# Reciprocal square roots by logarithm, exponential and one Newton step

## The edit

The reciprocal root was twelve steps on VectorE: the added epsilon, a shift, an integer guess and three Newton steps of three operations. Now ScalarE computes exp(-0.5 ln v) into y and VectorE makes one Newton step of three operations. For the pixels ScalarE does so in the token function behind the first round's squares (for the first clip, ahead of its taps); for the tokens behind the last round's squares. VectorE's queue waits for both results, and the loop's step count falls from 122 to 86.

```diff
+            def rstd(y, v, s, eps=0.0):
+                nc.scalar.activation(y, v, ACT.Ln, bias=eps).then_inc(s_ln, 1)
+                ln_steps[0] += 1
+                act.wait_ge(s_ln, ln_steps[0] + ln_steps[1])
+                nc.scalar.activation(y, y, ACT.Exp, scale=-0.5).then_inc(s, 1)
+
+            def taps_rstd_guess(n):
+                act.wait_ge(s_v1, n + 1)
+                rstd(y1[:], var1[:], s_r1)
...
                     if r:
                         squares(n, b, r - 1)
+                    if r == 1 and more:
+                        taps_rstd_guess(n + 1)
                     if r == NR // 2 and more:
                         taps_exp(n + 1)
                 squares(n, b, NR - 1)
+                act.wait_ge(s_sq2, done(n))
+                rstd(y2[b][:], var2[b][:], s_r2, eps_t[0:P2, :])
...
             centre_kept(0, 0)
+            taps_rstd_guess(0)
             taps_exp(0)
...
-            def rsqrt(v, y, u, eps):
-                did(TS(v, v, eps, None, ALU.add))
...
-                did(TS(y.bitcast(I32), v.bitcast(I32), 1, None, ALU.logical_shift_right))
...
-                did(TS(y.bitcast(I32), y.bitcast(I32), -1.0, float(MAGIC), ALU.mult, ALU.add))
...
-                for _ in range(3):
+            def newton(v, y, u):
+                for _ in range(1):
                     did(TT(u, y, y, ALU.mult))
...
-                then(nc.vector.tensor_copy(var1[:], ps_l[:, :, HK:HK + 1].rearrange("p j o -> p (j o)")))
-                through(rsqrt(var1[:], y1[:], u1[:], LN_C_EPS))
+                TS(var1[:], ps_l[:, :, HK:HK + 1].rearrange("p j o -> p (j o)"), LN_C_EPS, None, ALU.add).then_inc(s_v1, 1)
+                dve.wait_ge(s_r1, n + 1)
+                through(newton(var1[:], y1[:], u1[:]))
...
                 dve.wait_ge(s_sq2, done(n))
-                yield from rsqrt(var2[b][:], y2[:], u2[:], LN_T_EPS)
+                dve.wait_ge(s_r2, n + 1)
+                did(TS(var2[b][:], var2[b][:], LN_T_EPS, None, ALU.add))
+                yield
+                settle()
+                yield from newton(var2[b][:], y2[b][:], u2[:])
```

More of the change, by code:

```diff
@@ L149, in metaformer @@
         y1 = sb("y1", [P1, J1])
+        eps_t = sb("eps_t", [C, 1])
         u1 = sb("u1", [P1, J1])
@@ L160, in metaformer @@
         var2 = [sb(f"var2{b}", [P2, J2]) for b in range(2)]
-        y2 = sb("y2", [P2, J2])
+        y2 = [sb(f"y2{b}", [P2, J2]) for b in range(2)]
         u2 = sb("u2", [P2, J2])
@@ L232, in metaformer @@
         s_ones, s_pad = sem("ones_set"), sem("pad_set")
+        s_v1, s_r1, s_r2 = sem("pixel_variance"), sem("pixel_rstd"), sem("token_rstd")
         s_rt, s_rtc = sem("router_centred"), sem("router_kept")
@@ L245, in metaformer @@
         s_rk, s_rkr, s_idx, s_sc = sem("ranks"), sem("ranks_read"), sem("rows_ready"), [sem(f"scattered{b}") for b in range(2)]
+        s_ln = sem("rstd_logs")
         s_dve, s_acc, s_tab, s_padw = sem("dve_step"), sem("taps_summed"), sem("table"), sem("pads_out")
@@ L340, in _ @@
             nc.gpsimd.memset(meancol[:], 1.0 / C).then_inc(s_ones, 1)
+            nc.gpsimd.memset(eps_t[:], LN_T_EPS).then_inc(s_ones, 1)
             nc.gpsimd.memset(ones2[:], 1.0).then_inc(s_ones, 1)
@@ L488, in second_rows @@
                 nc.scalar.copy(r16[:, :, 1, 0:2 * C], r16[:, :, 0, 0:2 * C]).then_inc(s_rowc, 1)
+            ln_steps = [0, 0]
+            act.wait_ge(s_ones, 4)
             centre_kept(0, 0)
+            taps_rstd_guess(0)
             taps_exp(0)
@@ L512, in clip @@
                     tokens(n + 1, 1 - b, more > 1)
-            pipeline(act, clip)
+            pre = list(ln_steps)
+            LNS = 4
+            with act.Fori(0, CLIPS // 2 - 1) as it:
+                ln_steps[0], ln_steps[1] = pre[0], it * LNS
+                for b in range(2):
+                    clip(it * 2 + b, b, 2)
+            assert ln_steps[0] - pre[0] == LNS, ln_steps
+            ln_steps[1] = 0
+            for b in range(2):
+                clip(CLIPS - 2 + b, b, 1 - b)
             def gelu(i, k):
@@ L539, in _ @@
             pe.wait_ge(s_cst, 48)
-            pe.wait_ge(s_ones, 3)
+            pe.wait_ge(s_ones, 4)
             nc.tensor.matmul(ps[:, 0, 0:E], centre[:, 0:C], router[:], start=True, stop=True).then_inc(s_rt, 1)
@@ L744, in _ @@
             TT, TS, STT, RED = nc.vector.tensor_tensor, nc.vector.tensor_scalar, nc.vector.scalar_tensor_tensor, nc.vector.tensor_reduce
-            def rsqrt(v, y, u, eps):
-                did(TS(v, v, eps, None, ALU.add))
-                yield
-                settle()
-                did(TS(y.bitcast(I32), v.bitcast(I32), 1, None, ALU.logical_shift_right))
-                yield
-                settle()
-                did(TS(y.bitcast(I32), y.bitcast(I32), -1.0, float(MAGIC), ALU.mult, ALU.add))
-                yield
-                settle()
-                for _ in range(3):
+            def newton(v, y, u):
+                for _ in range(1):
                     did(TT(u, y, y, ALU.mult))
@@ L846, in route @@
                 dve.wait_ge(s_sq2, done(n))
-                yield from rsqrt(var2[b][:], y2[:], u2[:], LN_T_EPS)
-                yb2 = y2[:].rearrange("p (j o) -> p j o", o=1)
+                dve.wait_ge(s_r2, n + 1)
[3 more added lines that the diff above has]
+                yield from newton(var2[b][:], y2[b][:], u2[:])
+                yb2 = y2[b][:].rearrange("p (j o) -> p j o", o=1)
                 dve.wait_ge(s_hi, n + CREDIT)
@@ L997, in _ @@
             convolve(0, 0, iter(()))
-            PER = 122
+            PER = 122 - 36
             pre = step[1]
```

## The program it belongs to

```python
# x: (32, 128, 14, 14) float32; the 32 images are 4 clips of 8 frames
def _ln_c(v, eps=1e-06):                       # over the 128 channels of a pixel
    m = jnp.mean(v, axis=1, keepdims=True); s = jnp.var(v, axis=1, keepdims=True)
    return (v - m) / jnp.sqrt(s + eps)
def _ln_t(v, eps=1e-05):                       # over the 128 channels of a token
    m = jnp.mean(v, axis=-1, keepdims=True); s = jnp.var(v, axis=-1, keepdims=True)
    return (v - m) / jnp.sqrt(s + eps)

# _L0_conv_ref: 20 logits a pixel (4 heads x 5 taps), softmax over the taps,
# then a causal sum over 5 frames with these weights
# _L0_ffn_ref: softmax over 8 experts, top 2, gelu MLP 128 -> 512 -> 128 of each
x = x + _L0_conv_ref(_ln_c(x), L0_conv_W_weight)
t = _to_tokens(x)
t = t + _L0_ffn_ref(_ln_t(t), L0_ffn_Wr, L0_ffn_W1, L0_ffn_W2)
x = _from_tokens(t, x)
```

## Baseline

| what | value |
|---|---|
| device time, median of three | 488.09 us (487.94 to 489.11) |
| profiled execution | 486.44 us, span 484.6 us |
| busy TensorE / VectorE / ScalarE / GpSimd | 323.6 / 323.8 / 188.5 / 271.0 us |
| mean granted TensorE clock | 0.798 of full speed |
| chain that ended last, by engine | PE 36%, POOL 21%, DVE 15%, issue 13%, DMA 7%, ACT 2% |
| largest line of the chain | POOL slot_rows L357, 17% |

### Profiler output for the unedited kernel

How to read it: one execution, slowest core, us unless ns; L and a number is a source line. 1 busy time by engine, 2 the same in 40 slices (tenths; PEclk the granted TensorE clock), 3 DMA queues, 4 the chain that set the end, 5 groups by cost and what they waited for, 6 DMA issues and landing times.

```text
span 484.6 us, 9415 instructions
## 1 busy us (share of the span) xinstructions
PE 323.6 (67%) x2925; PEld 265.0 (55%) x2926; DVE 323.8 (67%) x617; ACT 188.5 (39%) x353; POOL 271.0 (56%) x245
## 2 busy tenths in 40 slices
PE   2737944588589833614840576899999999994252
PEld 1633634247437710513830455789898989894242
DVE  0383598688868899877750323678777778783373
ACT  1202933541743452435420221556565656563000
POOL 5000291000677578777777777777777777776000
PEclk9999999665655665556885977999999999999555
DMA  8900000200311111141412222333333323230999
GB/s 225 305 0 2 0 0 1 68 0 0 102 43 39 32 43 34 44 117 55 129 44 60 68 58 63 93 88 94 92 87 87 85 79 87 77 87 7 240 290 259
DMA packets 50317, 39.76 MB, mean 82 GB/s; under 512 B 6431, under 2 KB 44877, under 8 KB 50299
## 3 DMA queue, kind: packets, MB, share of 16 engines
q1 hardware_dynamic: 39840, 21.85, 18.2%
q0 software_dynamic: 7488, 13.10, 8.9%
q10 hardware_dynamic: 2971, 4.60, 3.2%
HBM read 22.17 MB, written 18.27 MB: 83 GB/s over the span
## 4 chain that ended last, share of the span: by engine, by line
PE 36%; POOL 21%; DVE 15%; issue 13%; DMA 7%; SPq 4%; ACT 2%; POOLq 1%; DVEq 0%; ACTq 0%
POOL slot_rows L357 17%; DVE acc L837 4%; POOL expert_rows L385 4%; PE ps L551 4%; PE ps L675 4%; PE ps L676 4%; PE ps L677 4%; SPq L328 4%; PE ps L690 4%; PE ps L689 4%; PE ps L691 4%; DMA big<-in_L_ffn_W 3%; PE ps L586 3%; PE ps L664 2%; PE ps L565 2%
## 5 line engine op out<-in xcount | busy, mean ns | idle before, releaser
L357 POOL DMA_INDIRECT slot_rows<-rows,idx x112 | 123.5, 1103 | 85.7 <-DVE idx L921 52.2
L518 ACT ACTIVATE xc<-ps,zscale 128x1024 f32<-128x1024 f32 x58 | 64.6, 1114 | 104.6 <-PE ps L677 104.6
L689 PE MATMUL ps<-w2hi,xc 128*128 x448 | 79.1, 221 | 0.0
L690 PE MATMUL ps<-w2lo,xc 128*128 x448 | 78.9, 220 | 0.0
L691 PE MATMUL ps<-w2hi,xs 128*128 x448 | 78.8, 220 | 0.0
L1019 DVE TENSOR_SCALAR xc<-xc,hscale 128x1024 f16<-128x1024 f32 x57 | 43.1, 757 | 51.7 <-PE ps L691 51.7
L1021 DVE SCALAR_TENSOR_TENSOR xs<-xc,hscale 128x1024 f16<-128x1024 f32 x57 | 73.2, 1284 | 2.0
L385 POOL DMA_INDIRECT expert_rows<-xs,acc x56 | 63.4, 1132 | 19.2 <-issue 16.5
L675 PE MATMUL ps<-xs,w1hi 128*128 128x256 f16 x232 | 67.4, 291 | 0.2 <-DVE xs L1015 0.2
L676 PE MATMUL ps<-xs,w1hi 128*128 128x256 f16 x232 | 67.3, 290 | 0.0
L677 PE MATMUL ps<-xs,w1lo 128*128 128x256 f16 x232 | 67.2, 290 | 0.0
(11 more groups left out here) (155 smaller groups left out, 651.6 us busy)
## 6 DMA issues: line engine op xcount, KB each, us to landing
acc<-slot_rows SPq DMA_DIRECT2D x45, 130.0 KB, 2.2
xs<-in_x SPq DMA_DIRECT2D x4, 784.0 KB, 5.2
big<-expert_rows SPq DMA_DIRECT2D x8, 392.0 KB, 7.9
out<-x_all SPq DMA_DIRECT2D x8, 392.0 KB, 6.9
big<-in_L_ffn_W ACTq DMA_DIRECT2D x1, 2048.0 KB, 8.6
prod<-slot_rows SPq DMA_DIRECT2D x14, 130.0 KB
slot_rows<-rows,idx POOLq DMA_INDIRECT x112, 2.3
slot_rows<-pad SPq DMA_DIRECT2D x8, 130.0 KB
```

The source lines that it names most:

```text
L357: nc.gpsimd.indirect_dma_start(slot_dram, bass.IndirectOffsetOnAxis(idx[b][:, j, q:q + 1], 0), rows[b][:, j, q, :], None).then_inc(s_sc[b] ...
L518: nc.scalar.activation(hf[k].rearrange("p (u f) -> p u f", u=2), ps_h[k], ACT.Gelu, scale=zscale[:, 0:1]).then_inc(s_gelu, 1)
L689: nc.tensor.matmul(dst, hh, hi[c], start=(c == 0), stop=False)
L690: nc.tensor.matmul(dst, hh, lo[c], start=False, stop=False)
```

## A guess before measuring

The prediction took the serial token-stage path, clip after clip, then GpSimd's scatters, to bound the kernel. Terms -1.2 + 2.7 + 5.3 = +6.8 gave 494.9 us; 9.8 us of reloads made it 504.7 us, range 492 to 508.

## Measured

Change in run time: +2.9%.

The changed kernel takes 501.89 us (501.77 to 502.04) against 488.01 us for the kernel before in the same runs: a ratio of 1.0292, 95% interval 1.0252 to 1.0332, slower by 13.9 us. The profiled execution took 501.77 us, its span 498.6 us against 484.6.

The account below looks back on a forecast made before the run.

Parts of the forecast that it names:

- reloads: ScalarE reloads its function table between logarithm and exponential, two loads a root, 1.28 us each: 9.8 us more, chance 0.55.
- The root's place in ScalarE's queue: Tap root's logarithm and exponential queue behind the first round's squares: logits product 1.2 us later, 1.5 us in the clip before.
- The rows' wait: In the convolution, low-half rows moved four units earlier wait for ScalarE's high half: 2.3 to 3.0 us a clip, two clips.
- The first clip: The first clip's tap root, with ScalarE idle, gains about 1.2 us; reloads there would add 2.6 us.
- the second clip's placing: In the token stage, a delay up to the second clip's placing of rows moves the end by as much.
- the eight steps: Eight of VectorE's twelve steps a reciprocal root are removed, about 0.21 us each.

## Review

### Why the prediction was right, and where its steps were off

**The main cause: reloads.** The prediction left open whether logarithm and exponential reload ScalarE's function table at each alternation, held that for a little likelier than not (0.55), and put the time at 504.7 us with reloads and 494.9 us without. The changed kernel took 501.89 us (488.01 before) and has sixteen table loads of 1283 ns, two a root. With one set that holds both functions loaded once by hand, and nothing else altered, the kernel took 491.86 us, a ratio of 1.0101 where the change has 1.0292; with 5 routing steps ahead of the convolution instead of 13 the same edit took it from 493.27 to 485.08 us (1.0212 to 0.9985). In both pairs the 95% intervals part. The reloads cost 1.9 to 2.3% by the ratios, 9 to 11 us, the larger part of the 13.9. The prediction's 9.8 us was the right size.

The Trainium skill ("ScalarE: Activation LUTs", "Table sets: the hidden batching unit") has logarithm and exponential share one set, so that one after the other takes one load. The set is there, as the kernel with two loads in all shows; but the loads of the changed kernel, which asks for none by name, did not use it, and the trace's sixteen decide. The Trainium skill, on the same page ("What ACT_TABLE_LOAD costs"), puts a switch at about 2.66 us with a drain; here two switches lengthened VectorE's wait by 2.69 us, 1.35 us each, and the measurement decides.

**Why they cost anything.** ScalarE is busy for only 43% of the span, yet thirteen of the sixteen loads stand between a variance and a root that VectorE needs on the way to the row numbers: it waited 5.83 us for the third clip's pixel root and 2.12 us for the second clip's token root, and with one set 3.14 us and not at all. Of the other three, one lay in idle time ahead of the first clip's variance (19.16 us), and the last clip's two delayed row numbers that GpSimd did not wait for.

**The root's place in ScalarE's queue.** The prediction had the logits product 1.2 us later without reloads, since the root stands behind the first round's squares, and 3.8 us with them. In the third clip it came 3.85 us later behind the variance (6.71 against 2.86 us), with one set 1.16 us (4.02 against 2.86): right. In the clip before, 1.5 us later without reloads was the estimate. There the product came 2.9 us later with one set (5.71 against 2.80 us from the variance), but the kernel before then waited 1.98 us for the softmax's exponential and this one 0.54, so that 1.5 us were left. The remedy is smaller than the loss looks: with one set and the root ahead of the squares it took 1.41 us, but the softmax's exponential, still in its old place, then kept VectorE waiting 1.65 us instead of 0.53. What was left of the gain, 1.5 us a clip in the trace, is not shown in the time: 1.0081 against 1.0101 of the kernel before, with overlapping intervals.

**The rows' wait.** The prediction charged 2.3 to 3.0 us in each of two clips because eight fewer steps bring the low-half rows ahead of ScalarE's high half. The wait is there (2.66 us idle of VectorE), and putting the rows back behind the eighth unit shortened the turn of the pipeline (from the first clip's row numbers to the second's) by 3.23 us with reloads and 3.12 us without. But this step's term of the sum, 5.3 us, is not what the trace after shows over the trace before: from the first unit to the end of the convolution the second clip went from 24.6 to 26.0 us, the third from 25.2 to 26.0, together 2.2 us. What the step left out is TensorE's clock, which ran higher in the changed kernel's two stretches (0.62 of 2.4 GHz against 0.57 and 0.50). At like clocks the wait costs 2.6 to 3.3 us a clip (the last section), so the 2.3 to 3.0 us were about right for the wait alone. It also left out the last clip's convolution, which has no such wait and is 1.5 us shorter (21.0 to 19.6 us).

**The first clip.** By the prediction a gain of 1.2 us less 2.6 us of reloads was to make the first clip's logits product 1.4 us later. It came 1.42 us later, by other terms: that the number fits is luck. From variance to product it took 2.70 us against 2.80: the gain paid for the one reload on the path, the other being hidden. The variance itself came 1.5 us late (30.06 against 28.54). For 1.1 us of that VectorE waited for the logits behind the program's first table load, which in the changed kernel stands behind ScalarE's wait for TensorE: at 11.70 us instead of 10.04, with the first copy at 13.00 instead of 11.47. The other 0.4 us is the reduction of the weights ahead of it on VectorE, which started that much later (24.55 against 24.16). With the load by hand the load stood at 10.03 again and this wait was gone, but the variance still came at 29.69, as the weights arrived later (25.35).

**What carries the delay to the end.** The prediction had the second clip's placing set it. With one set it does, and with the reloads most of the delay still comes that way; but there the third clip's row numbers come last: 18.8 us later, they ate 5.6 us of slack, and GpSimd waited 1.86 us for them. Two roots that the prediction left out of its sum make the third clip later than the second. The fourth clip's pixel root took 6.50 us from variance to product against 2.80 before (3.82 with one set). The third clip's token root has no centring matmuls beside it, and its reloads cost 2.0 us (13.40 us from the fourth clip's logits product to its first unit, 11.41 with one set). The second clip's delay was 13.7 us, so the number hardly changed (14.0 us of span); the step did.

**The sum, term by term.** The prediction's 16.6 us (504.7 less 488.1) are 1.4 for the first clip, 9.9 for the two pixel roots and two token roots behind it, and 5.3 for the rows' wait. Up to the second clip's row numbers the traces show 1.4, 10.1 (from variance to first unit 21.8 and 20.1 us against 16.6 and 15.3) and 2.2: together 13.7. So the rows' wait is the term that came short, by 3.1 us, and as far as the traces show the clock is the reason; that the third clip's row numbers then cost the end little more is the slack's doing and was not foreseen.

**What the eight steps were worth.** The prediction counted eight steps less a root; the pixels' root lost nine, since the copy of the variance now adds the epsilon. With the reloads removed, the rows back behind the eighth unit and the pixels' root ahead of the squares the kernel took 484.31 us, 0.9962 of the kernel before (0.9913 to 1.0011). In the changed kernel 10.7 us of VectorE's busy time went; in this kernel that is worth at most 0.9% of the time, and no gain is shown. Little of it reaches the path: from the variance past the softmax's exponential the second and third clip took 6.37 and 4.59 us, against 6.32 and 4.92 before, as the exchange with ScalarE takes the place of the steps.

### What to carry to other kernels

Before moving a function to ScalarE, count the alternations of its functions in program order and look for table loads in the trace: two functions that one set could hold are not thereby loaded from one set. A short result fetched from another engine costs that engine's queue ahead of it, and so does the next result fetched from there. Where side work is handed out by counted steps beside a loop, removing steps moves all that follow, also onto waits that they used to miss.

### What the runs showed of the hardware

In the second and third clip the convolution's length goes with TensorE's granted clock, which changes between its two levels, 2.4 GHz (1.00) and 1.2 GHz (0.50), at different times in different executions. Windows from the first unit to the end of the convolution (stretch, length, busy time of each engine, granted clock, share and rate of DMA). The kernel before, second and third clip:

```profile
96.40:121.00 24.60, 21.02 (x98) 14.30 (x97) 20.85 (x44) 7.73 (x7) 0.00 (x0) 0.57 0.00 0
137.80:163.00 25.20, 22.52 (x99) 15.19 (x97) 20.90 (x44) 7.78 (x7) 19.04 (x18) 0.50 0.15 42
```

The kernel with one set and 5 steps, where the rows stand as in the kernel before:

```profile
97.10:120.00 22.90, 19.17 (x98) 13.95 (x97) 20.59 (x44) 7.77 (x7) 0.00 (x0) 0.64 0.00 0
138.10:161.10 23.00, 19.28 (x98) 14.05 (x97) 20.64 (x44) 7.84 (x7) 18.12 (x17) 0.64 0.14 41
```

The changed kernel, and then the kernel with one set, both with 13 steps:

```profile
103.00:129.00 26.00, 19.94 (x97) 14.52 (x97) 19.26 (x37) 7.48 (x7) 0.00 (x0) 0.62 0.00 0
150.70:176.70 26.00, 19.94 (x97) 14.51 (x97) 19.29 (x37) 7.48 (x7) 16.67 (x14) 0.62 0.12 34
```

```profile
95.90:123.70 27.80, 22.41 (x98) 15.19 (x97) 19.34 (x36) 7.56 (x8) 0.00 (x0) 0.50 0.00 0
141.50:167.80 26.30, 20.10 (x98) 14.52 (x97) 19.24 (x36) 7.80 (x7) 20.13 (x18) 0.62 0.14 41
```

At 0.50 the stretch is 1.5 to 2.3 us longer than at 0.62 to 0.64 with the same steps in the same order, and at like clocks the 13 steps cost 2.6 us (27.8 against 25.2) to 3.3 us (26.3 against 23.0). The full level lay over the centring matmuls: in the changed kernel at 151.0 to 154.5 (1.00, two of them in 0.93 us), in the kernel before they ran at 0.50 (two in 1.67 us).

```profile
138.00:143.00 5.00, 4.64 (x9) 1.33 (x8) 3.76 (x12) 1.20 (x3) 3.78 (x5) 0.50 0.16 47
```

```profile
151.00:154.50 3.50, 2.70 (x8) 0.96 (x8) 3.21 (x11) 1.36 (x2) 2.64 (x3) 1.00 0.17 50
```

TensorE was busy 4.64 of 5.0 us in the first and 2.70 of 3.5 us in the second, with waits for VectorE's products between. Why the level comes at one time and not at another was not tried; the kernel with one set has both in one execution. In the first clip the clock on record does not go with the length: the stretch took 35.7 us at 1.00 in the kernel before and in the changed kernel, and 32.0 us at 0.61 with one set and the root ahead of the squares. There the matmul that spreads the tap weights tells more. At about 46 us both records say 1.00, but it took 0.50 us in the kernel before, as long as at 145.11 with 0.50 on record, and 0.34 us in the other kernel, as long as at 151.36 in the changed kernel with 1.00 on record:

```profile
46.96 0.50 PE L586 MATMUL ps<-wT,tapsel 60*128 60x392 bf16 x1
```

```profile
46.07 0.34 PE L619 MATMUL ps<-wT,tapsel 60*128 60x392 bf16 x1
```

In these traces the clock on record is thus to be read beside a matmul's duration. Runs of the kernel before spread from 480.36 to 489.29 us beside the experiments, with mean clocks from 0.726 to 0.808 that do not order the times (482.80 us at 0.741, 488.96 us at 0.804). That is why the ratios carry their intervals, and why a turn of one trace is read beside the clock of its convolution.
